# A decoder layer on eight cores: more ring buffers for streamed weights, and new places for loads, sums and roundings

### What is the reference?

```python
x = x + xattn(layernorm(x), mask, ctx, ctx)   # (4,128,1024), ctx (4,2048,1024)
x = x + attn(layernorm(x))
x = x + ffn(layernorm(x))

# xattn: Q, K_new, V_new = x @ Wq.T + bq, x @ Wk.T + bk, x @ Wv.T + bv; the last 128 rows of
#   ctx are replaced by K_new and V_new; softmax(Q K^T / 32 + mask) V over 2048 keys
# attn: q, k, v = x @ Wq, x @ Wk, x @ Wv (16 heads of 64); rotary on q and k;
#   scores = (q k^T) * decay (causal, no softmax); out = scores v; rms_norm(out) * w @ Wo
# ffn:
def weight_quant(w):
    s = 1.0 / clip(mean(abs(w)), 1e-5)            # a mean over the whole 4096 x 1024 matrix
    return clip(round(w * s), -1, 1) / s
h = silu(bit_linear(x, w_gate)) * bit_linear(x, w_up)   # bit_linear: 8-bit rows of x, ternary w
h = rms_norm(h, ln_weight)
out = bit_linear(h, w_down)
```

### Which lines change?

```diff
@@ -42,9 +42,9 @@
 ULQ, ULV, UWO = ULK + 8, ULK + 16, ULK + 24
 UNITS = ULK + 32
 
-LOADS = [UC[0], *UQ, *UC[1:4], *UK[0:4], *UC[4:8], *UK[4:8], *UC[8:12], *UV[0:4], *UC[12:], *UV[4:8], *range(ULK, UNITS)]
-
-R, RL, RX = 8, 4, 4
+LOADS = [0, 12, 1, 5, 3, 4, 7, 8, 2, 6, 15, 13, 14, 9, 11, 23, 22, 10, 21, 19, 20, 17, 16, 18, 28, 30, 29, 26, 31, 25, 24, 32, 45, 38, 27, 37, 36, 33, 42, 34, 43, 35, 39, 41, 44, 40, 46, 48, 47, 49, 51, 50, 52, 55, 53, 54, 56, 57, 58, 59, 60, 62, 61, 63, 64, 65, 67, 66, 68, 69, 70]
+
+R, RL, RX = 12, 8, 4
 
 
 def ring_slots():
@@ -69,25 +69,25 @@
 NF = 3 * NG
 
 FREED = [n for n in range(NG) if n % 4]
-UP_ROOMS = [8 * n for n in FREED] + [188, 196, 144, 152]
-DOWN_ROOMS = [UP_ROOMS[n] for n in FREED] + [176, 128, 136, 0]
-
-GATE_BEFORE = [5, 10, 12, 15, 15, 16, 20, 21, 22, 24, 24, 26, 28, 28, 28, 28]
-UP_BEFORE = [34, 35, 36, 36, 38, 38, 39, 39, 40, 41, 41, 41, 42, 43, 43, 47]
-DOWN_BEFORE = [59, 63, 65, 67, 71, 71, 71, 71, 71, 71, 71, 71, 71, 71, 71, 71]
-
-ACT_SUMS = {'exp0': 6, 'scores1': 11, 'keys13': 16, 'keys23': 22, 'own': 32, 'output': 38, 'tokens': 40, 'gated0': 43, 'gated2': 44, 'hidden': 46}
-ACT_ROUNDS = {'exp2': 15, 'own': 33}
-DVE_SUMS = {'keys03': 7, 'pt2': 12}
-DVE_TERNS = {'max2': 4, 'keys20': 8, 'keys23': 16, 'krot': 32}
-MEAN_SUM = {'tokens': 1, 'hqb': 2, 'scores2': 0}
-MEAN_TAKE = {'max2': 0, 'tokens': 1, 'hqb': 2}
-MEAN_MATMUL = {'thq': 2, 'weights20': 0, 'q0': 1}
+UP_ROOMS = [8 * n for n in FREED] + [204, 212, 160, 168]
+DOWN_ROOMS = [UP_ROOMS[n] for n in FREED] + [192, 128, 136, 0]
+
+GATE_BEFORE = [5, 6, 11, 18, 18, 21, 23, 23, 23, 23, 25, 27, 29, 30, 30, 30]
+UP_BEFORE = [38, 40, 40, 42, 42, 42, 42, 42, 42, 42, 43, 43, 44, 45, 47, 48]
+DOWN_BEFORE = [58, 64, 64, 69, 71, 71, 71, 71, 71, 71, 71, 71, 71, 71, 71, 71]
+
+ACT_SUMS = {'exp0': 4, 'keys00': 6, 'scores1': 11, 'keys11': 12, 'keys12': 13, 'keys13': 15, 'scores2': 16, 'keys23': 18, 'scores3': 23, 'exp3': 24, 'own': 29, 'lkT': 32, 'vtok': 33, 'output': 36, 'residual': 38, 'tokens': 40, 'squared1': 42, 'gated2': 43, 'squared3': 44}
+ACT_ROUNDS = {'keys13': 6, 'exp2': 8, 'keys21': 9, 'keys23': 15, 'own': 25, 'lkT': 32, 'gated0': 33, 'gated3': 35}
+DVE_SUMS = {'pt0': 2, 'merged0': 4, 'keys10': 5, 'merged1': 6, 'scores2': 9, 'keys23': 12, 'pt3': 17, 'qrot': 20, 'oT': 21, 'hidden0': 22, 'hidden1': 40}
+DVE_TERNS = {'max2': 5, 'keys20': 7, 'keys21': 8, 'merged2': 12, 'scores3': 14, 'max3': 16, 'krot': 23, 'qrot': 25, 'oT': 32, 'hqT': 33}
+MEAN_SUM = {'scores2': 0, 'tokens': 1, 'hqb': 2}
+MEAN_TAKE = {'max2': 0, 'tokens': 1, 'hqT': 2}
+MEAN_MATMUL = {'weights20': 0, 'k6': 1, 'thq': 2}
 MEAN_BANK = (6, 3, 0)
 MEAN_BLOCK = min(int(point[-2]) for point in MEAN_MATMUL if MEAN_MATMUL[point] == 0)
 
-ROUNDED_ON_DVE = ((0, 2, 5, 7, 9, 10, 11, 12, 13, 15), (0, 2, 11), (0, 2, 3, 8, 10, 12))
-SUMMED_ON_DVE = ((0, 1, 5, 8, 10, 12), (1, 3, 5, 6, 7, 12, 13, 15), (10, 14))
+ROUNDED_ON_DVE = ((0, 4, 5, 6, 11, 12, 13, 15), (0, 2, 4, 5, 6, 7), (0, 1, 2, 6, 7, 10, 13))
+SUMMED_ON_DVE = ((0, 2, 4, 5, 9, 12, 15), (1, 3, 4, 6, 12, 13, 14, 15), (8, 13, 14))
 
 
 def dma_order():
@@ -135,43 +135,43 @@
         ring = [at(f"ring{s}", 128 + 4 * s if s < R else 112 + 4 * (s - R), [P, 1024], F32) for s in range(R + RX)]
-        keysT = at("keysT", 188, [P, EB, 512], F32)
-        x = at("x", 160, [P, E], F32)
+        keysT = at("keysT", 204, [P, EB, 512], F32)
+        x = at("x", 176, [P, E], F32)
...
-        at_small = [204 * KIB]
+        at_small = [220 * KIB]
@@ -189,11 +189,8 @@
-        kmax = small("kmax", [P, KB])
-        negmax = small("negmax", [P, KB])
-        rsum = small("rsum", [P, KB])
-        alpha = small("alpha", [P, KB])
-        den = small("den", [P, KB])
+        softmax = small("softmax", [P, 5, KB])
+        kmax, negmax, rsum, alpha, den = (softmax[:, n, :] for n in range(5))
@@ -1185,7 +1182,7 @@
-    nc = _bacc.Bacc("TRN2", target_bir_lowering=False, num_devices=CORES)
+    nc = _bacc.Bacc("TRN2", target_bir_lowering=False, num_devices=CORES, dynamic_dma_scratch_size=256)
```

More of the change, by code:

```diff
@@ L137, in build @@
         ring = [at(f"ring{s}", 128 + 4 * s if s < R else 112 + 4 * (s - R), [P, 1024], F32) for s in range(R + RX)]
-        keysT = at("keysT", 188, [P, EB, 512], F32)
-        x = at("x", 160, [P, E], F32)
[L140 to L169, removed]
+        keysT = at("keysT", 204, [P, EB, 512], F32)
+        x = at("x", 176, [P, E], F32)
+        xT = at("xT", 180, [P, EB, P], F32)
@@ new lines, in build @@
+        vnew = at("vnew", 188, [P, E], F32)
+        bvrow = at("bvrow", 188, [1, E], F32)
+        stage = at("stage", 188, [P, E], F32)
+        ktok = at("ktok", 188, [P, E], F32)
+        qT = at("qT", 192, [P, EB, P], F32)
+        pT = at("pT", 196, [P, BT, P], F32)
+        junk = at("junk", 202, [P, 2048], FP8)
+        octx = at("octx", 184, [P, E], F32)
+        sc = at("sc", 198, [P, 2, 512], F32)
+        rot1 = at("rot1", 196, [P, E], F32)
+        otok = at("otok", 180, [P, E // 2], F32)
@@ new lines, in build @@
+        asb = at("asb", 176, [P, 2, 512], F32)
+        xd = at("xd", 184, [P, E // 2], F32)
+        rot2 = at("rot2", 188, [P, E], F32)
+        oT = at("oT", 188, [P, EB, OWN], F32)
+        lkT = at("lkT", 192, [P, EB, P], F32)
+        vtok = at("vtok", 196, [P, E], F32)
+        lqT = at("lqT", 200, [P, EB, OWN], F32)
+        xn3 = at("xn3", 176, [P, E // 2], F32)
+        hw = at("hw", 176, [P, IH], F32)
+        xq16 = at("xq16", 188, [P, E // 2], I16)
+        xqb = at("xqb", 190, [P, E // 2], BF16)
@@ L170, in build @@
+        hid = at("hid", 188, [P, 2, 512], F32)
+        lnw = at("lnw", 180, [2 * IC, 2, 512], F32)
+        xqT = at("xqT", 200, [P, EB, OWN], BF16)
         hq16 = at("hq16", 96, [P, IH], I16)
         hqb = at("hqb", 100, [P, IH], BF16)
-        hqT = at("hqT", 160, [P, IH // P, P], BF16)
-        at_small = [204 * KIB]
+        hqT = at("hqT", 176, [P, IH // P, P], BF16)
+        at_small = [220 * KIB]
         def small(name, shape, dt=F32):
```

### What does the profiler show before the change?

One profiled execution on the slowest core, in us unless ns is written; L12 is line 12 of the kernel. 1 busy time (PEld: TensorE's weight loads), 2 busy tenths in 40 slices (PEclk: granted clock), 3 DMA queues, 4 the chain that ended last, 5 costly groups with the idle time before them and its releaser, 6 DMA issues.

```text
span 328.3 us, 2388 instructions; the slowest of 8 cores (321.3 to 328.3 us)
## 1 busy us (share of the span) xinstructions
PE 250.5 (76%) x842; PEld 116.0 (35%) x842; DVE 172.4 (52%) x221; ACT 150.0 (46%) x160; POOL 4.4 (1%) x16
## 2 busy tenths in 40 slices
PE   0699894999969997899893996686979929803564
PEld 0446431554525444444342342132463214302111
DVE  1302110257111979599814993999521050558993
ACT  1102144150403778152100660999029158785992
POOL 0000000000000000000000000000000010000000
PEclk9999985788886888888666689879876978965587
DMA  6999999999999959999999979889994999990001
GB/s 178 312 330 294 308 338 328 280 323 330 288 233 333 341 182 287 318 317 340 335 350 337 357 235 320 254 276 309 348 333 151 288 326 333 340 394 28 0 0 34
DMA packets 18910, 90.39 MB, mean 275 GB/s; under 512 B 2377, under 2 KB 2761, under 8 KB 12754
## 3 DMA queue, kind: packets, MB, share of 16 engines
q1 hardware_dynamic: 17728, 88.87, 82.3%
q10 hardware_dynamic: 1170, 1.36, 1.9%
HBM read 89.96 MB, written 0.26 MB: 275 GB/s over the span
## 4 chain that ended last, share of the span: by engine, by line
PE 44%; DMA 26%; DVE 17%; ACT 6%; issue 4%; SPq 1%; ACTq 1%; POOL 0%; DVEq 0%; POOLq 0%
PE ps L871 15%; DMA ffn_raw<-wf 9%; DMA ring<-ctx 8%; PE ps L938 8%; PE ps L916 7%; DMA ring<-wl 7%; DVE w L609 5%; DVE tern L613 5%; PE ps L891 4%; PE ps L880 4%; ACT w L426 2%; DMA x<-x_in 2%; ACT junk L415 2%; DVE absacc L579 1%; PE ps L860 1%
## 5 line engine op out<-in xcount | busy, mean ns | idle before, releaser
L871 PE MATMUL ps<-ring,xT 128*128 128x512 f32 x160 | 84.4, 688 | 8.0 <-DMA ring<-wx 5.1
L415 ACT ACTIVATE junk<-ffn_raw 128x2048 fp8e4<-128x2048 f32 x32 | 61.1, 1910 | 35.0 <-DMA ffn_raw<-wf 34.0
L426 ACT ACTIVATE w<-ffn_raw,wscale 128x2048 int16<-128x2048 f32 x29 | 55.2, 1988 | 13.3 <-DVE wscale L596 13.3
L871 PEld LDWEIGHTS ps<-ring,xT 128*128 128x128 f32 x160 | 34.3, 220 | 55.4 <-issue 42.7
L613 DVE TENSOR_SCALAR tern<-w 128x2048 fp8e4<-128x2048 int16 (+1 forms) x48 | 48.5, 1046 | 2.8 <-ACT w L426 1.2
L579 DVE TENSOR_REDUCE absacc<-ffn_raw 128x1 f32<-128x2048 f32 x16 | 35.5, 2276 | 5.1 <-DMA ffn_raw<-wf 5.1
L938 PE MATMUL ps<-ring,pT 128*128 128x512 f32 x60 | 36.2, 742 | 1.7 <-DVE pT L690 1.7
L916 PE MATMUL ps<-keysT,qT 128*128 128x512 f32 x64 | 33.3, 682 | 0.9 <-DVE keysT L652 0.9
L891 PE MATMUL ps<-ident,ring 128*128 128x128 f32 x120 | 19.2, 316 | 7.8 <-DMA ring<-ctx 4.2
L443 ACT COPY keysT<-ps 128x512 f32<-128x512 f32 x15 | 8.8, 585 | 34.4 <-PE ps L891 34.3
L609 DVE TENSOR_SCALAR w<-ffn_raw,wscale 128x2048 int16<-128x2048 f32 x19 | 24.3, 1280 | 0.1
(11 more groups left out here) (140 smaller groups left out, 161.7 us busy)
## 6 DMA issues: line engine op xcount, KB each, us to landing
ffn_raw<-wf SPq DMA_DIRECT2D x48, 1024.0 KB, 15.4
ring<-wl SPq DMA_DIRECT2D x32, 512.0 KB, 6.5
ring<-wx SPq DMA_DIRECT2D x24, 512.0 KB, 14.0
ring<-ctx SPq DMA_DIRECT2D x15, 512.0 KB, 8.6
x<-x_in SPq DMA_DIRECT2D x1, 512.0 KB, 6.4
sc<-mask SPq DMA_DIRECT2D x2, 256.0 KB, 14.1
sc<-mask ACTq DMA_DIRECT2D x2, 256.0 KB, 9.2
asb<-decay ACTq DMA_DIRECT2D x1, 512.0 KB, 5.3
```

Source lines behind the costliest of these rows:

```text
L415: nc.scalar.activation(junk[:], raw[f][:], ACT.Abs, accum_out=absacc[:, f:f + 1], saturate=False).then_inc(abs_act, 1)
L426: nc.scalar.activation(w16[r], raw[r][:].rearrange("p (h c) -> p h c", h=2), ACT.Copy, scale=wscale[:, m:m + 1]).then_inc(round_act, 1)
L871: ins = nc.tensor.matmul(ps[:, b + h, :], lhs[:, c, :], ring[SLOT[units[c]]][:, 512 * h:512 * h + 512], start=(c == 0), stop=(stop and c = ...
```

### How fast was the old version?

| | before |
|---|---|
| three timed runs | 331.7 us (median), 330.41 and 332.13 |
| span of the profiled execution, slowest core | 328.3 us |
| spans of the eight cores in it | 321.3 to 328.3 us |
| moved by the slowest core | 90.39 MB, mean 275 GB/s |
| TensorE matmuls | 250.5 us busy (76%) |
| VectorE | 172.4 us busy (52%) |
| ScalarE | 150.0 us busy (46%) |
| longest terms of the chain that ended last | PE 44%, DMA 26%, DVE 17%, ACT 6% |

### What happened to the run time?

Run time went down by 3.1%.

The changed kernel takes 322.6 us at the median (320.32 to 327.38), against 331.4 us (329.34 to 332.13) for the kernel before in the same runs: a ratio of 0.9688, with a 95% interval of 0.9658 to 0.9718. It is faster by 3.1%. The prediction was 319 us, in a range of 311 to 328.

A forecast was written before the change was run, and what follows sets the result against it. The kernel was taken as bound first by its load stream, then by a tail behind it. From 331.7 us, 9 for holes and 2 for the tail gave 320.7, lowered to 319 for some load waits; range 311 to 328.

The forecast's parts named there:

- The stream's holes: Unused DMA share in the load stream at 118, 188, 204, 212 and 244 us: 12.3 us, 9 credited as gain.
- All eight units of Wo in flight, the hole at 244 us closes.: Second attention's output weights: eight late slots let all Wo loads start before their product, closing a 4.2 us hole.
- the tail: Rounding and last matmuls behind the stream, 28 us: ScalarE rounds nine down tiles instead of ten, saving 2 us.
- The path's waits for late weights: Critical path's waits of 8.3, 6.1 and 7.9 us: they shrink with the stream and are not counted again.
- The hole at 118 us: Unused DMA share at 118 us, 3.6 us: should shrink with twelve early slots and first roundings spread over more places.
- a third sum on VectorE costs nothing: Tail: a third down-tile sum on VectorE is free if the load stream ends earlier.
- The slower case, 336 us by late means: Ring loads pulled ahead of gate and up tiles delay the first two means; VectorE sums add 5 us; slower: 0.06.

### Why was the prediction right in time and wrong in one of its causes?

The kernel went from 331.4 to 322.6 us (ratio 0.9688, 0.9658 to 0.9718); 319 us had been forecast, and faster. The main cause of the gain is the ring for the second attention's weights, eight slots instead of four, and within it the loads of Wk, Wq and Wv. With eight slots for all of its weights and nothing else changed but the memory layout, the kernel took 324.3 us against 332.1 (0.9759, 0.9676 to 0.9843). Twelve early slots on top of it gave 324.2 us.

From the normalised tokens of the second attention to the end of the products of Wk, Wq and Wv a core takes 58.0 us before and 53.6 after, at the median of the eight. The lower memory base is not the cause, since the kernel with eight slots for Wo alone has it too and gained nothing (0.9977).

**The stream's holes, 9 of 12.3 us credited.** The size was nearly right. The last load landed at 285.8 us instead of 297.2, 11.4 us sooner, and on the slowest core the two stages that depend on the stream, the second attention and the hidden products, became 5.6 and 4.1 us shorter, 9.7 us in all. The mechanism was right too: the queue blocks in order, so a load that waits for a slot holds up every tile behind it. The Trainium skill says where such a wait sits, in DMA: Bandwidth & Descriptors, section Anatomy of one DMA — SWDGE (gpsimd) path: "DMA engines do not wait on semaphores", the wait is the issuing sequencer's. The trace agrees: the waits stand on the sync queue (110.2 us for one line before), while the DMA share falls to 0.58 in the stretch from 244 to 254 us.

**"All eight units of Wo in flight, the hole at 244 us closes."** This is the step that failed, with the tail below. The hole closed, but it was not worth its 4.2 us. With eight slots for Wo alone the share from 236 to 254 us was 0.98 to 0.99, and the kernel took 332.5 us against 333.4 on one chip (0.9977, 0.9939 to 1.0015), a gain of at most 2 us by that interval, and 333.8 against 333.3 on another (0.9946, 0.9869 to 1.0022). On that other chip the kernel with eight slots for all late weights took 328.9 us (0.987, 0.9814 to 0.9926). The two differ before 240 us, in the products of Wk, Wq and Wv: a DMA share of 1.00 against 0.89, and 53.2 to 56.4 us against 56.5 to 62.8 us for the stretch up to their end on the eight cores. A hole was priced by its area; what it costs depends on whether the path stands on the stream there. The chain's three waits for late weights before (22.3 us) all lie in the products of Wk, Wq and Wv. Wo's product stood on its loads for little: its 32 matmuls waited 0.8 to 3.3 us for them on the eight cores before and not at all after, and on the slowest core the product took 14.3 us with the hole and 14.6 us without. The hole did hold back the down tiles, since the chain before goes from the slots that Wo's product freed to a landing at 286.6 us. With eight slots for Wo alone the stream ended sooner (a DMA share of 0.28 from 290 to 295 us and none behind it, where the kernel before still had 0.99 and then 0.21 from 295 to 300 us), and the time did not follow. These two runs were on chips with a mean clock of 0.79 and 0.78; on one with a higher clock this kernel was not run.

**"The path's waits for late weights (8.3, 6.1 and 7.9 us) are not a second sum."** True as arithmetic, but this was where the largest part had to be looked for: the second attention gave 5.6 of 9.0 us. The forecast then took 1.7 us more for these same waits, from 320.7 to 319, with no term behind it, and they did not come on top.

**The hole at 118 us, "should shrink with twelve slots and spread roundings".** It did, from a share of 0.55 to 0.89, and it bought nothing visible: the second attention began at 177.6 us before and after, and the kernel with only the eight late slots left it at 0.42 and still had most of the gain. VectorE carried the path there, not the stream: in the kernel before, 26.4 of the chain's 39.5 us from 118.2 us on are its instructions, nearly all roundings and clamps. At the median of the eight cores the second attention began at 174.1 us instead of 175.8, but the kernels with the old places began it anywhere from 174.4 to 176.3.

**The tail, 2 us credited, and "a third sum on VectorE costs nothing".** Rounding and down products gave 1.0 us, not 2. The third sum did cost: from the quantised rows to the matrix's sum it takes 8.6 us instead of 6.9. VectorE's sums there start as soon as the rows are quantised, and they did so before as well (at 297.5 us, with the last tile landed at 297.2 us), so they lie on the path one behind the other: two took 4.5 us, three take 6.7. An earlier end of the stream does not hide one. With one of the three put ahead of the quantised rows that stretch took 7.5 us. So the tail cost 0.6 us in place of giving 2, a miss of 2.6 us. With the 1.7 us above, less the 0.7 us by which the two stages of the stream gave more than 9, that is the whole difference between the 12.7 us forecast and the 9.0 us by which the spans differ.

**The hidden products** were in the credit only as part of the stream. They became 4.1 us shorter on the slowest core and 2.2 us at the median of the cores, with ScalarE no longer waiting for landings between its steps (13.0 us in 5 waits before, the first 9.2 us of them mostly ahead of the stage, none after).

**The slower case, 336 us by late means.** It did not come: the first mean was known 3.8 us later than before (121.8 us against 118.0), the up matrix's sum 4.7 us sooner (199.4 against 204.1). But it is real. With the new places and only four late slots the up matrix's sum came at 220.0 us instead of 199.4, and the kernel took 354.2 us (1.0658, 1.0542 to 1.0774).

**What the new places add** to the slots stays open. The midpoints differ by 0.7% (0.9688 and 0.9759) in two groups of runs, within the wider interval; on one chip the changed kernel and the one with the slots for late weights alone took 328.6 and 328.9 us. The new order with the old points took 327.0 us against 332.1 (0.9812, 0.971 to 0.9914), so no gain of the order by itself is seen.

### What carries over to other kernels?

Where one in-order queue feeds several consumers, give slots first to the stretch where the consumer stands on each unit's landing, and price a hole in the stream by the wait on the path beside it, not by its area. Before one more reduction is put behind the end of the stream, look whether the ones already there wait for a landing: here they did not, and the third cost its full 2.2 us. Tables of places and the depth of a ring belong together; changed apart, as here with four slots under the new places, they can cost more than twice what they brought together (22 us lost, 8.8 us won).

### What did the runs show of the hardware?

The gain was smaller on the chips with the lower granted clock. The changed kernel took 322.6 us where the mean granted TensorE clock was 0.84 at the median of its executions, and 328.6 us on a chip with 0.79, while the kernel before took 331.4 and 333.3 us. The kernel with eight slots for all late weights took 324.3 us on a chip where the kernel before had a mean clock of 0.82 and 332.1 us, and 328.9 us on one where it had 0.78 and 333.3 us. So the kernel that waits more for its stream lost less by the clock. It shows in the product of Wo with all late weights on eight slots, 13.4 to 14.9 us on the eight cores of the first of these chips and 15.6 to 19.6 us on the second, here the latter (chain, start and length; L877 is Wo's product):

```profile
256.27 1.21 PE ps L877 x4
257.48 1.33 PE ps L1052 x2
258.81 1.91 PE ps L877 x4
260.72 2.00 PE ps L1052 x2
262.72 1.93 PE ps L877 x4
```

TensorE had been multiplying without a break since 245.9 us when the same four matmuls went from 1.21 to 1.91 us. The granted clock was 0.81 of 2.4 GHz from 252 to 256 us and 0.50, the lower of the two levels (1.2 GHz), from 258.8 to 264.6 us. With the same kernel on the other chip it was 1.00 from 252 to 260 us, and the same four took 1.01 to 1.03 us.

In stretches of 18 us or more with the DMA share at 0.99 or above, the slowest core of an execution moved 310 to 349 GB/s while all eight streamed. The Trainium skill gives about 358 GB/s as the share of one core in DMA: Bandwidth & Descriptors, section Specifications; the traces come close to it and do not pass it over such a stretch.
